# A linear-attention block with a ternary FFN: the second M in two halves, the first FFN quarters loaded ahead of the last residual tile, and the last Q unit turned into other banks

### Which function is being tuned?

```
q, k, v = x Wq^T + bq, x Wk^T + bk, x Wv^T + bv          # 16 heads of 64
q, k    = exp(q - max over the head), exp(k - max over the head)
kv      = sum over s of k^T v ;  ksum = sum over s of k
y       = (q kv) / (q . ksum + 1e-6)
x1      = layernorm(x + y Wo^T + bo)
W1, W2  = clip(round(W / (mean|W| + 1e-5)), -1, 1)
out     = layernorm(x1 + relu(x1 W1^T + b1) W2^T + b2)
```

### What does the change do?

In the second merge, tiles 0 to 7 go behind Q unit 8 and its output projections of unit 7; tiles 8 to 15 stay behind Q unit 9. The load of Wo's slabs 4 to 7 goes to unit 8, behind its residual tiles. The quarters of the first FFN group are issued in unit 15, ahead of its residual tiles. The last Q unit is turned into banks 0 to 3, inside the second output projection of unit 14, and x1 of unit 14 is turned behind the first output projection of unit 15. ScalarE and VectorE get their work in the matching order, and the first operands of the FFN are made between parts of units 14 and 15.

```diff
@@ -406,6 +406,10 @@
     def token_tile(n, r):
 
         return 2 * n + 1 - r
+
+    def q_banks(n, r):
+
+        return PB[2 * r:2 * r + 2] if n == NM - 1 else PB[4 + 2 * r:6 + 2 * r]
 
     def tiles(u):
 
@@ -579,16 +583,17 @@
                 load_x(NM + n + 2)
             if n == 1:
                 load_wo(0, range(6, NP))
-            if n == NS + 1:
-                load_wo(1, range(4, NP))
+            if n == NM - 1:
+                load_quarters(0)
             if n:
                 load_xt(n, 0)
                 load_xt(n, 1)
+            if n == NS:
+                load_wo(1, range(4, NP))
             if n == NS - 1:
                 load_ksrep(1)
             if n == 4:
                 load_wo(1, range(4))
-        load_quarters(0)
         e.wait_ge(t_qtr, 4 * NM)
         for j in range(4):
             load_w1(j)
@@ -764,13 +769,15 @@
                                        kvacc[si][:, pr * 129:pr * 129 + 128], ident[:])
                 last.then_inc(t_kvt, 1)
 
-        def merged(si):
+        def merged(si, ks):
             e.wait_ge(v_kvt, 2 * si + 2)
-            if si:
-                e.wait_ge(s_x1T, 4 * NS)
-            for k in range(16):
+            for k in ks:
                 pr, hf = divmod(k, 2)
                 n = 16 * si + k
+                if si and k in (0, 2):
+                    e.wait_ge(v_o, 4 * (NS - 1) + k + 2)
+                elif si and k == 8:
+                    e.wait_ge(s_x1T, 4 * NS)
                 if k >= 4:
                     e.wait_ge(v_ml, n - 3)
                 if k == 0:
@@ -789,12 +796,18 @@
             e.wait_ge(v_qn, 2 * n + r + 1)
             if n == 0:
                 e.wait_ge(v_ml, 16)
+            elif n == NS:
+
+                e.wait_ge(v_ml, 24)
+            elif n == NM - 1:
+                e.wait_ge(v_qe, 6 * NM)
             else:
                 e.wait_ge(v_o, 4 * (n - 1) + 2 * r + 2)
+            banks = q_banks(n, r)
             for rr in range(2):
                 for k in range(4):
                     c = 4 * rr + k
-                    last = e.transpose(PB[4 + 2 * r + rr][:, k * 128:(k + 1) * 128],
+                    last = e.transpose(banks[rr][:, k * 128:(k + 1) * 128],
                                        qs[r][:, c * 128:(c + 1) * 128], ident[:])
                 last.then_inc(t_qtr, 1)
 
@@ -803,12 +816,17 @@
             e.wait_ge(v_qTl, 4 * n + 2 * r + 2)
             if 1 <= n <= NM - 2:
                 e.wait_ge(s_x1T, 4 * (n - 1) + 2 * r + 2)
+            elif n == NM - 1:
+                e.wait_ge(v_o, 4 * (n - 1) + 2 * r + 2)
             pa, pb, qh, ql = PB[4 + 2 * r], PB[5 + 2 * r], qTh[r], qTl[r]
             for c in range(NP):
                 if n % NS == 0 and c in (0, NP - 1):
                     e.wait_ge(v_ml, 16 * si + (14 if c == 0 and r == 0 else 16))
                 if n == 0 and r == 0 and c == 5:
                     q_transposed(0, 1)
+                if n == NM - 2 and r == 1 and c == 5:
+                    q_transposed(NM - 1, 0)
+                    q_transposed(NM - 1, 1)
                 sp = c == NP - 1
                 e.matmul(pa[:, :], qh[:, c, :], mh[:, c, 0:512], start=(c == 0), stop=False)
                 e.matmul(pb[:, :], qh[:, c, :], mh[:, c, 512:1024], start=(c == 0), stop=False)
@@ -820,10 +838,8 @@
 
         def x1_transposed(n, r, banks):
             e.wait_ge(s_ln1, 6 * (2 * n + r + 1))
-            if n < NM - 2:
+            if n < NM - 1:
                 e.wait_ge(v_qTl, 4 * (n + 1) + 2 * r + 2)
-            elif n == NM - 2:
-                e.wait_ge(v_qe, 6 * NM)
             for rr in range(2):
                 for k in range(4):
                     c = 4 * rr + k
@@ -955,18 +971,18 @@
                     elif n >= 2:
                         x1_transposed(n - 2, 1, (p6, p7))
             if n == 1:
-                merged(0)
+                merged(0, range(16))
                 q_transposed(0, 0)
                 kv_transposed(1, (p2, p3))
             if n == NS + 1:
-                merged(1)
+                merged(1, range(8, 16))
             if n:
                 o_proj(n - 1, 0)
                 o_proj(n - 1, 1)
+            if n == NS:
+                merged(1, range(8))
+        o_proj(NM - 1, 0)
         x1_transposed(NM - 2, 0, (p0, p1))
-        q_transposed(NM - 1, 0)
-        q_transposed(NM - 1, 1)
-        o_proj(NM - 1, 0)
         x1_transposed(NM - 2, 1, (p2, p3))
         o_proj(NM - 1, 1)
         for P in range(NPAIR):
@@ -1044,10 +1060,10 @@
                 e.activation(kvTh[:, 4 * rr:4 * rr + 4, :].rearrange("p a b -> p (a b)"), banks[rr][:, :],
                              AF.Identity).then_inc(s_kvt, 1)
 
-        def m_hi(si):
+        def m_hi(si, ks):
             if si:
                 e.wait_ge(t_o, 2 * NS)
-            for k in range(16):
+            for k in ks:
                 pr, hf = divmod(k, 2)
                 e.wait_ge(t_m, 16 * si + k + 1)
                 e.activation(mh[:, pr, hf * 512:hf * 512 + 512], mbank[k % 4][:, :], AF.Identity).then_inc(s_mh, 1)
@@ -1093,7 +1109,7 @@
                 if n:
                     e.wait_ge(t_o, 2 * (n - 1) + r + 1)
                 e.activation(qTh[r][:, 4 * rr:4 * rr + 4, :].rearrange("p a b -> p (a b)"),
-                             PB[4 + 2 * r + rr][:, :], AF.Identity).then_inc(s_qTh, 1)
+                             q_banks(n, r)[rr][:, :], AF.Identity).then_inc(s_qTh, 1)
 
         def x1_turned(n, r):
             if n < NM - 2:
@@ -1228,12 +1244,14 @@
         for n in range(NM):
             if n >= 2:
                 ln1_sum(n - 2, 1)
+            if n == NS + 1:
+                m_hi(1, range(8))
             q_start(n)
             if n >= 2:
                 ln1_rest(n - 2, 1)
             if n == 1:
                 kv_hi(0)
-                m_hi(0)
+                m_hi(0, range(16))
                 q_hi(0, 0)
                 kv_hi(1)
                 q_hi(0, 1)
@@ -1244,24 +1262,25 @@
                 x1_turned(n - 2, 0)
                 x1_turned(n - 2, 1)
             if n == NS + 1:
-                m_hi(1)
+                m_hi(1, range(8, 16))
             q_exp(n, 0)
             q_exp(n, 1)
             if n:
                 ln1_sum(n - 1, 0)
+                if n == NM - 1:
+                    x_operand_hi(0, 0)
                 ln1_rest(n - 1, 0)
-        x1_turned(NM - 2, 0)
         q_hi(NM - 1, 0)
         q_hi(NM - 1, 1)
+        x_operand_hi(0, 1)
         ln1_sum(NM - 2, 1)
         ln1_rest(NM - 2, 1)
-        for i in range(4):
+        for i in range(2, 7):
             x_operand_hi(0, i)
-        x1_turned(NM - 2, 1)
+        x1_turned(NM - 2, 0)
         ln1_sum(NM - 1, 0)
         ln1_rest(NM - 1, 0)
-        for i in range(4, 7):
-            x_operand_hi(0, i)
+        x1_turned(NM - 2, 1)
         for P in range(NPAIR):
             g, j = divmod(P, NJ)
             if P in (2, 4):
@@ -1671,8 +1690,8 @@
                                        kvTh[:, 4 * rr:4 * rr + 4, :].rearrange("p a b -> p (a b)"),
                                        op0=OP.mult, op1=OP.subtract).then_inc(v_kvt, 1)
 
-        def m_lo(si):
-            for k in range(16):
+        def m_lo(si, ks):
+            for k in ks:
                 pr, hf = divmod(k, 2)
                 cols = slice(hf * 512, hf * 512 + 512)
                 e.wait_ge(s_mh, 16 * si + k + 1)
@@ -1745,7 +1764,7 @@
             for rr in range(2):
                 e.wait_ge(s_qTh, 4 * n + 2 * r + rr + 1)
                 e.scalar_tensor_tensor(qTl[r][:, 4 * rr:4 * rr + 4, :].rearrange("p a b -> p (a b)"),
-                                       PB[4 + 2 * r + rr][:, :], 1.0,
+                                       q_banks(n, r)[rr][:, :], 1.0,
                                        qTh[r][:, 4 * rr:4 * rr + 4, :].rearrange("p a b -> p (a b)"),
                                        op0=OP.mult, op1=OP.subtract).then_inc(v_qTl, 1)
 
@@ -2091,6 +2110,8 @@
             more = n + 1 < NM
             if n >= 2:
                 o_out(n - 2, 1)
+            if n == NS + 1:
+                m_lo(1, range(8))
             if more:
                 x_lo(w, 0)
             if n >= 2:
@@ -2127,7 +2148,7 @@
                 q_max(n, 0)
             q_c12(n)
             if n == 1:
-                m_lo(0)
+                m_lo(0, range(16))
                 q_lo(0, 0)
                 q_norm(0, 1)
                 kv_lo(1)
@@ -2135,7 +2156,7 @@
                 q_bias(n, 0)
                 q_max(n, 0)
             elif n == NS + 1:
-                m_lo(1)
+                m_lo(1, range(8, 16))
             q_bias(n, 1)
             q_max(n, 1)
             if more:
@@ -2150,17 +2171,19 @@
                 q_norm(n, 1)
             if n:
                 o_out(n - 1, 0)
+                if n == NM - 1:
+                    x_operand(0, 0)
                 ln1_mean(n - 1, 0)
+        x_operand(0, 1)
+        x_operand(0, 2)
+        q_lo(NM - 1, 0)
         o_out(NM - 2, 1)
```

(5 more changed lines are left out.)

### What did one profiled run look like?

One profiled execution on the slowest core, in us unless ns is written; L12 is line 12 of the kernel. 1 busy time (PEld: TensorE's weight loads), 2 busy tenths in 40 slices (PEclk: granted clock), 3 DMA queues, 4 the chain that ended last, 5 costly groups with the idle time before them and its releaser, 6 DMA issues.

```text
span 3010.4 us, 48805 instructions; the slowest of 8 cores (2994.9 to 3010.4 us)
## 1 busy us (share of the span) xinstructions
PE 2919.7 (97%) x17460; PEld 1727.9 (57%) x17460; DVE 2123.3 (71%) x2693; ACT 897.8 (30%) x1523; POOL 487.0 (16%) x465
## 2 busy tenths in 40 slices
PE   4999999998999999999999999999999999999998
PEld 1455445554455444455888888888864444444443
DVE  8776688887877777775576666666558767676763
ACT  4344401001343333334444443334311111111112
POOL 0110023331121111112111111111121112121111
PEclk8999999999999999999999999999999999999999
DMA  5666623337133332324644344543543333343331
GB/s 147 204 200 219 222 84 109 102 119 227 57 112 117 108 119 84 101 83 133 215 156 153 120 158 155 162 136 129 200 175 126 126 140 128 124 154 112 140 126 42
DMA packets 174604, 415.80 MB, mean 138 GB/s; under 512 B 12368, under 2 KB 94304, under 8 KB 164384
## 3 DMA queue, kind: packets, MB, share of 16 engines
q1 hardware_dynamic: 135328, 269.27, 27.6%
q0 software_dynamic: 39040, 143.42, 13.5%
HBM read 268.98 MB, written 143.66 MB: 137 GB/s over the span
## 4 chain that ended last, share of the span: by engine, by line
PE 91%; DVE 3%; DMA 3%; issue 2%; ACT 1%; SPq 0%; DVEq 0%; ACTq 0%; POOL 0%; POOLq 0%
PE p L919 13%; PE p L918 13%; PE p L873 13%; PE p L875 13%; PE p L667 9%; PE p L669 9%; PE p L670 9%; PE p L737 2%; PE p L813 2%; PE p L816 2%; PE p L817 2%; PE p L814 2%; PE p L818 2%; PE p L815 2%; DMA xb<-xfm 1%
## 5 line engine op out<-in xcount | busy, mean ns | idle before, releaser
L873 PE MATMUL p<-boph,w1s 128*128 128x256 bf16 x3584 | 786.3, 273 | 6.6 <-DVE bopl L1794 5.1
L875 PE MATMUL p<-bopl,w1s 128*128 128x256 f16 x3584 | 786.3, 273 | 0.0
L873 PEld LDWEIGHTS p<-boph,w1s 128*128 128x128 fp8e4 x3584 | 351.5, 98 | 50.1 <-issue 8.8
L875 PEld LDWEIGHTS p<-bopl,w1s 128*128 128x128 fp8e4 x3584 | 351.5, 98 | 41.4
L919 PE MATMUL p<-w2b,lS 128*128 128x512 fp8e4 x768 | 291.1, 379 | 0.0
L918 PE MATMUL p<-w2b,fS 128*128 128x512 fp8e4 x768 | 291.1, 379 | 0.0
L918 PE MATMUL p<-w2b,fA 128*128 128x512 fp8e4 x512 | 194.0, 379 | 0.0
L919 PE MATMUL p<-w2b,lA 128*128 128x512 fp8e4 x512 | 194.0, 379 | 0.0
L1827 DVE TENSOR_TENSOR lA<-fA 128x2048 f16<-128x2048 f32 x48 | 139.8, 2912 | 61.9 <-DMA fA<-hd 61.8
L1827 DVE TENSOR_TENSOR lS<-fS 128x2048 f16<-128x2048 f32 x64 | 169.3, 2646 | 4.8
L670 PE MATMUL p<-wkT_,xlo 128*128 128x512 bf16 x448 | 172.5, 385 | 0.0
(11 more groups left out here) (310 smaller groups left out, 5861.4 us busy)
## 6 DMA issues: line engine op xcount, KB each, us to landing
hd<-st POOLq DMA_DIRECT2D x128, 512.0 KB, 5.4
fA<-hd SPq DMA_DIRECT2D x64, 1024.0 KB, 6.8
xa<-xfm SPq DMA_DIRECT2D x32, 512.0 KB, 6.0
xb<-xfm SPq DMA_DIRECT2D x32, 512.0 KB, 7.2
gsl<-w1r SPq DMA_DIRECT2D x32, 512.0 KB, 5.2
gsl<-w2r SPq DMA_DIRECT2D x32, 512.0 KB, 5.6
wsl<-w1r SPq DMA_DIRECT2D x32, 512.0 KB, 3.4
xt<-xtm SPq DMA_DIRECT2D x32, 512.0 KB, 3.4
```

Source lines behind the costliest of these rows:

```text
L873: e.matmul(bank[:, 0:256], w1s[:, j, i, c, :], boph[g % 2][:, i, c, :], start=(not adds and c == 0), stop=False, skip_group_check=adds)
L875: last = e.matmul(bank[:, 0:256], w1s[:, j, i, c, :], bopl[g % 2][:, i, c, :], start=False, stop=(c == 3), skip_group_check=adds)
```

### What were the times without the change?

| what | value |
|---|---|
| time, median of 3 runs | 3016.87 us (3012.75 to 3268.26) |
| the profiled execution's own time | 3012.26 us |
| its span, slowest core | 3010.4 us (the cores: 2994.9 to 3010.4) |
| TensorE matmul busy | 2919.7 us, 97% |
| VectorE, ScalarE, GpSimd busy | 2123.3 us (71%), 897.8 us (30%), 487.0 us (16%) |
| mean granted TensorE clock, slowest core | 0.989 |
| chain that ended last | TensorE 91%, VectorE 3%, DMA 3%, issue 2%, ScalarE 1% |

### What was expected?

The prediction took TensorE, busy for 97% of the span, to set the end. Its terms gave 3016.9 - 8 (merge) - 9 (FFN start) + 3 (new waits) = 3003 us, range 2996 to 3011.

### Faster or slower?

Change in run time: -0.35%.

The median of 22 runs is 3003.95 us, beside 3016.68 us for the kernel before on the same chip; the ratio is 0.9965, 95% interval [0.9948, 0.9982], so 10.6 us (5.4 to 15.7). The change makes the kernel faster by about a third of a per cent, less than 2%. Some runs of either kernel fall into a slower state, in which the cores of a die show a lower granted clock: the ratio is that of the other runs, while the medians, 12.7 us apart, take in all of them.

What follows compares the result with a forecast made beforehand.

Steps and rivals of the forecast that it cites:

- 8 us off for the second merge: Second merge: TensorE's 5.1 us wait for a slab of Wo and about 2.7 us of lost clock, all taken as removed.
- The FFN term, 9 us: Start of the first FFN group: waits of 5.1 and 1.0 us and some 3 us of clock removed by issuing quarters earlier.
- The allowance against, 3 us: New small waits in the merge's two halves and at the last Q unit's turned tiles: three of 1.1 us, 3 us.
- The 1.1 us wait for the last Q unit's tiles: End of the Q stage: TensorE still waits 1.1 us for the last Q unit's turned tiles, as before.
- The strongest way to the other side: FFN start: quarters land no sooner, ScalarE and VectorE stand behind them, TensorE idles some 10 us at low clock; 3020 us.
- The sum: Whole kernel: 3016.9 us less 8 for the merge and 9 for the FFN's start, plus 3 for new waits, 3003 us.

### Why the prediction came out right, and where a term was mis-sized

The prediction took 8 us off for the second merge (a wait for a slab of Wo and the low clock behind it), 9 us for the start of the FFN (late operands and the low clock behind them), and put 3 us against them for new waits, which gave 3003 us.

**The main cause.** The quarters of x1 for the first FFN group came too late, and their early load removes that: moved alone in the old kernel, with nothing else changed, it gave 7.2 us (ratio 0.9976 [0.9966, 0.9987]), and the first FFN stage went from 790.7 to 785.5 us on the mean of the cores, the value of the whole change. Splitting the second merge gives 3.1 us more in its stretch when done alone. With the 0.7 us of the free banks and the new order that is 5.1 + 3.1 + 0.7 = 8.9 us on the mean of the cores, against 3.3 + 0.7 + 5.1 = 9.1 us for the whole change.

**The slow cores gained most at the FFN's start.** The quarters took longer to land on some cores than on others, and the slowest cores were among the late ones. In the kernel before the first FFN stage took 792.7, 795.5 and 792.8 us on the cores with spans 3009.0, 3010.4 and 3009.0 us, and 788.1 to 789.9 us on the other five; the median time from issue to landing was 10.1, 10.9 and 9.3 us on the three and 7.5 to 9.1 us on the five. Core 0 and core 2 (the slowest), from 1420 to 1460 us, busy us by engine (TensorE first), granted clock in the third column from the end:

```profile
1420.00:1460.00 40.00, 37.79 (x344) 33.33 (x342) 18.35 (x35) 21.43 (x39) 5.67 (x8) 1.00 0.91 281
...
1420.00:1460.00 40.00, 33.90 (x244) 25.27 (x243) 22.64 (x35) 23.05 (x39) 2.82 (x4) 0.87 0.81 263
```

Core 0 waited 0.2 us for operands and 1.8 us for VectorE behind the residual tile and kept the full clock; core 2 waited 5.1 and 1.0 us and fell to the half clock behind it. With the change every core takes 785.5 to 785.7 us here, so the early load takes most from the cores that set the time: 9.8 us on core 2 (795.5 - 785.7), 2.7 us on core 0 (788.2 - 785.5). How much of this reaches the time is not shown. Between the two profiled executions the span fell by 7.6 us on the slowest core and by 7.0 us on the mean of the cores, less than the 9.1 us of the three stretches, because the stretches outside them, the start and the second FFN stage, were 2.0 us longer on the mean in the execution after. The interval of the time, 5.4 to 15.7 us, holds the 9.1 us as well as more.

**The FFN term, 9 us, was right for the core it was read from.** Its parts were about 6 us of waits and 3 us of clock; that core's FFN stage fell by 9.8 us. The prediction took one core's wait for all; the mean is 5.1 us.

**The allowance against, 3 us, was too small for the merge, and so its net gain was put too high.** What the split removed was sized rightly for the profiled core: the 5.1 us wait, 0.3 us at its end, and the low clock of thirteen matmuls, 2.6 us, together 8.0 us; on the eight cores the wait for the slab was 3.6 to 5.6 us, with a granted clock of 0.94 on five and 0.97 on three from 1070 to 1130 us. The slabs then land in time, as forecast: no wait for them is left. What failed is the allowance for the new waits, three of 1.1 us with the full clock kept. The first half stands right behind an output projection, where ScalarE first ends the norm of one tile and does the sum of the next, and only then the first eviction. Timelines of ScalarE and of TensorE in the kernel after:

```profile
1090.36 1.04 ACT L1131 ACTIVATE junk<-x 128x1024 bf16<-128x1024 f32 x1
1091.31 0.19 ACT L1131 ACTIVATION_READ_ACCUMULATOR junk<-x 128x1 f32 x1
1091.40 2.03 ACT L1069 ACTIVATE mh<-p 128x512 bf16<-128x512 f32 x4
```

```profile
1087.53 0.38 PE L791 MATMUL p<-wo,kvTh 128*128 128x512 bf16 x1
...
1087.96 0.38 PE L793 MATMUL p<-wo,kvTl 128*128 128x512 bf16 x1
...
1092.91 0.38 PE L791 MATMUL p<-wok,kvTh 128*128 128x512 bf16 x1 [2.02 <-DVE ml L1698]
1093.13 0.38 PE L792 MATMUL p<-wok,kvTh 128*128 128x512 bf16 x1
...
1094.75 0.63 PE L792 MATMUL p<-wok,kvTh 128*128 128x512 bf16 x1
1095.17 0.63 PE L793 MATMUL p<-wok,kvTl 128*128 128x512 bf16 x1
...
1097.62 0.38 PE L675 MATMUL p<-wqT_,xlo 128*128 128x512 bf16 x1
1097.83 0.38 PE L672 MATMUL p<-wqT_,xa 128*128 128x512 bf16 x1
```

The first tile was multiplied by 1088.3 us, but its eviction began only at 1091.4, and with four banks TensorE stood 2.0 us until 1092.9. From 1094.0 to 1097.6 us nine matmuls then took 3.6 us instead of the 1.9 us of the full clock, 1.7 us lost. With the waits of 0.5, 2.3 and 0.3 us the new merge costs 4.8 us on this core, where the old one cost 8.0: 3.2 us gained, and its stretch is 619.2 - 615.8 = 3.4 us shorter. The mean of the cores is 3.3 us, and 3.1 us with the split alone. With ScalarE's sum put behind the evictions the 2.0 us wait was 1.0 us, the clock stayed at 1.00, and the stretch was 613.2 us instead of 614.6 us.

The steps of the low clock are 1095.17 - 1094.75 = 0.42 us from one 512-column matmul to the next, against 0.21 to 0.22 us at the full clock: these are the levels of 1.2 and 2.4 GHz. The Trainium skill, "TensorE: Matmul & The Clock Gate", section "Wait — 56ns, not 53.3ns?", gives 426.7 and 215.7 ns from start to start for such matmuls; the trace agrees.

**The 1.1 us wait for the last Q unit's tiles** was forecast to stay and did, although the tiles are turned 5.4 us earlier, counted from the last Q product (1395.8 - 1378.3 = 17.5 us behind it in place of 1402.6 - 1379.7 = 22.9 us): ScalarE turns to them only behind the first operand and the rest of the layer norm, at 1400.3 us. Since the kernel before has this wait too, it is no new cost, and the prediction should not have put it among the 3 us against the change.

**The strongest way to the other side**, ScalarE and VectorE standing behind late quarters, did not come: the first issue at 1379.2 us was 15 us ahead of the first use, and the last landing, at 1389.9 us at the latest, almost 5 us ahead of it.

**The sum** met the median within 1 us, and that is in part luck: the forecast was 3016.9 - 8 - 9 + 3 = 3003 us, the measured median 3003.95 us. On the profiled core the three stretches fell by 3.4 + 0.5 + 9.8 = 13.7 us where 14 had been forecast, since the errors were opposite: the merge gave 3.4 us where 8 less two waits of 1.1 us, so about 6 us, had been put down, while the FFN gave 0.8 us more, the turn gave 0.5 us that the sum did not have, and the third wait was no cost. On the mean of the cores they fell by only 9.1 us. And the forecast starts from a median of three runs of which one took 3268.26 us; from the 3012.26 us of the profiled execution the same sum gives 2998 us.

### What carries over to other kernels?

Where a stage starts with operands that come back through memory, issue their load at the moment the space is free, ahead of transfers that wait for later work: here one moved call gave the whole of the larger part. When a block is cut to let a load land, look at what the evicting engine does first at the new place, since a new wait, here of 2 us, can bring its own low clock. Read such a wait on every core: the one that sets the time may wait longest.

### What did the hardware show that was not expected?

The same load cost very different times on different cores of one execution: the wait for the first FFN operands was 0.2 us on core 0, 3.5 us on core 1 and 5.1 us on core 2 of the kernel before, with a granted clock of 1.00, 0.91 and 0.87 from 1420 to 1460 us. With the 1.8, 1.0 and 1.0 us behind the residual tile the three cores waited 2.0, 4.5 and 6.1 us, and their FFN stages of 788.2, 792.7 and 795.5 us were 2.7, 7.2 and 10.0 us longer than the 785.5 us of the early load alone. So the cost grew faster than the wait. Why the load was slower on some cores, no run here shows.

The same wait did not always bring the low clock. The new 2.0 us wait stood in the merge of all eight cores, in the kernel after and with the split alone, but the granted clock from 1070 to 1130 us fell to 0.97 on two cores in the one and on five in the other, and stayed at 1.00 on the rest. With the wait at 1.0 us it stayed at 1.00 on all eight. In these runs a wait of that size had a cost that differs between cores and executions by the 1.7 us worked out above.
